# Eight layer stages on eight cores: how a stage's semaphores are cleared

## What was changed

The numbers of a stage's semaphores are sorted and joined into runs of consecutive numbers, and each run is cleared by one instruction that takes a range.

```diff
+def runs(numbers):
+
+    out = []
+    for n in sorted(numbers):
+        if out and out[-1][1] == n:
+            out[-1] = (out[-1][0], n + 1)
+        else:
+            out.append((n, n + 1))
+    return out
...
     def clear(self):
         for sem in Stage.CLEARED:
             self.nc.release_semaphore(sem)
         Stage.CLEARED = list(self.sems)
-        for sem in self.sems:
-            self.nc.gpsimd.sem_clear(sem)
+        for first, end in runs(sem.num for sem in self.sems):
+            self.nc.gpsimd.sem_clear(range(first, end))
```

## The computation

```python
x = _layernorm(x + part(x))   # the eight parts in this order, one stage each in the kernel
# a0  windowed attention with bond and damage logits, horizon 64
# m0  mixture of experts: softmax over the top 2 of 8, and a shared expert
# a1  causal attention, 16 heads
# m1  mixture of experts: softmax, then top 2 of 8, and a gated shared expert
# a2  l2norm(q) * sum(l2norm(k) * v)
# m2  mixture of experts: sigmoid, top 4 of 32
# a3  differential attention, 16 heads
# f3  two layers of local attention (window 64) and a gated feed-forward
```

## The kernel as it stood

| | us |
|---|---|
| median of 2 runs | 662.62 |
| the two runs | 654.97, 670.28 |
| the profiled execution | 649.03 |
| its span on the slowest core (core 4) | 647.3 |
| spans of the 8 cores | 642.2 to 647.3 |
| mean granted TensorE clock, core 4 | 0.950 |

### Profiler output for the unedited kernel

The page is one execution under the profiler, slowest core; times in us unless marked ns, Lnnn a source line. Parts: engine busy times, 40 slices in busy tenths (PEclk is TensorE's granted clock), DMA queues, the critical chain, the costliest instruction groups (busy, mean ns, idle before and its releaser), DMA issues. The chain is left out here.

```text
span 647.3 us, 9384 instructions; the slowest of 8 cores (642.2 to 647.3 us)
## 1 busy us (share of the span) xinstructions
PE 528.7 (82%) x3441; PEld 233.7 (36%) x3451; DVE 417.7 (65%) x675; ACT 366.9 (57%) x596; POOL 165.1 (26%) x143
## 2 busy tenths in 40 slices
PE   4845755947788998899899998899999888888775
PEld 2211111425334434343444433222222345654554
DVE  4999998863337762674444446999980676457642
ACT  3999999941333664323622223288887574357534
POOL 3989896700002110000000001011010044104410
PEclk9799996966899999999999999999999996999898
DMA  8500005115645000000480002300000071007100
GB/s 253 185 0 1 1 1 163 34 63 134 223 157 143 1 2 2 0 2 0 155 278 0 1 1 74 98 0 2 2 2 1 1 166 30 2 6 163 28 1 17
DMA packets 22333, 38.68 MB, mean 60 GB/s; under 512 B 1984, under 2 KB 16096, under 8 KB 21776
## 3 DMA queue, kind: packets, MB, share of 16 engines
q1 hardware_dynamic: 18064, 35.99, 18.9%
q10 hardware_dynamic: 4224, 2.10, 1.4%
HBM read 26.55 MB, written 5.24 MB: 49 GB/s over the span
## 5 line engine op out<-in xcount | busy, mean ns | idle before, releaser
L1666 ACT ACTIVATE a_ring<-a_ring 128x3840 f32<-128x3840 f32 (+3 forms) x30 | 101.8, 3452 | 1.9 <-DVE a_ring L1772 1.7
L1572 PE MATMUL PS<-a_ring,w_a_later 128*32 128x464 f32 (+3 forms) x512 | 65.6, 635 | 36.6 <-ACT a_ring L1666 32.2
L1772 DVE SCALAR_TENSOR_TENSOR a_ring<-a_a_pad,a_pos,PS 128x464 f32<-128x464 f32 (+3 forms) x128 | 82.9, 715 | 0.2
L1186 ACT ACTIVATE a_probs<-PS 128x512 f32<-128x512 f32 x128 | 67.0, 604 | 24.7 <-PE PS L1078 23.7
L1246 DVE TENSOR_REDUCE a_mx<-PS 128x2 f32<-128x1024 f32 x64 | 74.3, 1218 | 3.0 <-PE PS L1067 2.8
L503 ACT ACTIVATE m_silu<-PS 128x512 f32<-128x512 f32 x43 | 25.5, 597 | 65.8 <-PE PS L442 65.8
L587 DVE TENSOR_TENSOR m_prod<-m_silu,PS 128x512 f32<-128x512 f32 x43 | 29.5, 687 | 44.9 <-ACT m_silu L503 30.0
L1472 POOL TENSOR_TENSOR a_ring<-a_d_pad,a_d_own 128x1920 f32<-128x1920 f32 (+3 forms) x14 | 55.2, 3987 | 8.8 <-PE PS L1572 8.7
L1472 POOL TENSOR_TENSOR a_ring<-a_d_pad,Y 128x1856 f32<-128x1856 f32 (+3 forms) x12 | 46.3, 3888 | 14.2 <-ACT Y L1649 10.4
L442 PE MATMUL PS<-X,w_m 128*128 128x512 f32 x86 | 45.4, 610 | 1.8 <-ACT m_silu L503 1.8
L460 PE MATMUL PS<-m_hid,w_m 128*128 128x512 f32 x86 | 44.8, 602 | 1.6 <-DVE m_hid L600 1.0
(11 more groups left out here) (348 smaller groups left out, 928.0 us busy)
## 6 DMA issues: line engine op xcount, KB each, us to landing
w_m<-m_f_dram SPq DMA_DIRECT2D x1, 4640.0 KB, 17.7
w_f<-f_f_dram SPq DMA_DIRECT2D x1, 4427.0 KB, 21.0
f_crossed<-f_turned_qk SPq DMA_DIRECT2D x32, 128.0 KB, 2.4
w_m<-m_f_dram SPq DMA_DIRECT2D x1, 2692.5 KB, 18.9
scratch<-a_probs SPq DMA_DIRECT2D x8, 256.0 KB, 2.2
a_band<-scratch SPq DMA_DIRECT2D x8, 256.0 KB, 4.5
a_band<-scratch ACTq DMA_DIRECT2D x8, 256.0 KB, 5.7
f_v_even<-f_v SPq DMA_DIRECT2D x16, 128.0 KB, 2.4
```

The costliest lines, as they stand in the source:

```text
L1186: act.activation(probs[:, step % RING, j, :], PS[:, 4 + v % 3, :], ACT.Exp).then_inc(exped, 1)
L1572: mm = pe.matmul(PS[32 * c:32 * c + 32, bank, t0:], W[wname][:, 32 * k:32 * k + 32], data[:, n % RING, c, t0:], start=(k == 0), stop=(k == 3))
L1666: act.activation(both, both, ACT.Gelu).then_inc(gelu_done, 1)
L1772: m = dve.scalar_tensor_tensor(bond[:, n % RING, c, t0:], a_pad[:, g, d + t0:d + T], pos[:, d:d + 1], PS[:, OWN_A, t0:], ALU.add, ALU.subt ...
```

## A guess before measuring

It took the kernel, where the change acts, as bound by short chains at stage borders; 2.4 + 2.7 + 0.3 + 3.3 = 8.7 us off near 653 made 645.0 us likeliest, range 638.0 to 657.0.

## On the chip

The kernel now needs 1.0% less time.

| | before | after |
|---|---|---|
| median of runs, us | 652.02 (10 runs) | 645.67 (11 runs) |
| profiled execution, us | 649.03 | 645.59 |
| its slowest core | core 4, 647.3 | core 6, 643.8 |
| spans of its 8 cores | 642.2 to 647.3 | 637.2 to 643.8 |

The ratio is 0.9897, with a 95% interval of 0.9879 to 0.9916: 1.0% faster, or 6.7 us of 652.02 (the medians differ by 6.35). Executions in which the cores of one die ran longer at a lower granted clock are left out of the ratios, so this one stands on more and other runs than the two known beforehand.

A forecast was written before the change was run, and what follows sets the result against it.

The forecast's parts named there:

- What a clear costs: GpSimd at stage borders: first memset at 171.43 us, after more than 50 clears, so one costs about 0.08 us.
- That the numbers are mostly consecutive: Allocator's semaphore numbers: if mostly consecutive, a few clears per stage remain; if scattered, nothing changes, near 655 us.
- First expert stage: Routing starts at most about 3.4 us earlier, until TensorE's logits; TensorE recovers about 2.4, chiefly split weights and first silu.
- Second expert stage: Start of the second expert stage: same form as the first, about 2.7 us gained.
- Third expert stage: Start of the third expert stage: fewer clears precede and a sigmoid stands on the way, about 0.3 us gained.
- The attention stages do not wait for GpSimd's entry: Borders into the attention stages: they do not wait for GpSimd's entry; no gain counted there.
- The end: Last barrier: SyncE's 3.3 us wait, with only the last stage's over 50 clears left, should go entirely.
- the forecast's sum of 8.7 us: Whole kernel: gains at three expert stages and the end, 2.4 + 2.7 + 0.3 + 3.3 = 8.7 us, some 1.3%.
- The feared side: Eight borders: a ranged clear costing say 2 us beyond the singles, on the path, gives about 670 us; chance 0.03.

## Review

### Why the prediction came out

**The main cause.** The kernel went from 652.02 to 645.67 us (ratio 0.9897) because three waits behind GpSimd's queue of single semaphore clears ended earlier: VectorE's for GpSimd's two memsets at the first and the second expert stage (2.6 and 2.9 us of stage length) and SyncE's in the last barrier (3.1 us). With single clears kept and only those memsets moved to VectorE, the expert stages gained the same 2.6 and 2.9 us. With ranged clears behind the last stage alone, the end shrank by 3.1 us, and the expert stages took as long as before (ratio 0.9948). With ranged clears at just the three borders in question the ratio was 0.9878 (0.9847 to 0.991), the whole gain.

**What a clear costs.** The forecast took 0.08 us from a gap of about 4 us with more than 50 clears in it. Clearing every semaphore twice lengthened four waits by 0.071 to 0.074 us for each added clear, so the mechanism was right and the price about a tenth too high.

**That the numbers are mostly consecutive** was an assumption of the forecast; 290 clears became 13.

**First expert stage: 2.4 us expected, 2.6 measured on the median core.** The forecast let TensorE recover 2.4 of at most 3.4 us and gave no sum for it. The two waits of TensorE that it named, for the split weights and behind the first silu, were 1.84 and 0.29 us in this stage of the kernel before (timeline of core 4):

```profile
174.85 1.13 PE L442 MATMUL PS<-X,w_m 128*128 128x512 f32 x2 [0.29 <-ACT m_silu L503]
...
178.67 0.42 PE L479 MATMUL PS<-wb_const,m_parts 128*96 128x128 bf16 x4 [1.84 <-DVE m_parts L579]
```

They make 2.1, so that 2.4 came so near is in part luck. Nor is the gain a single number: it was 0.9, 2.6 or 3.4 us by core, and the granted clock at the stage's start (the share of TensorE's full speed that the chip allowed) goes with it. Three cores of the kernel after, in the stretch from 165 to 175 us (busy us and count by engine, granted clock, DMA share, GB/s):

```profile
core 0: us, PE busy (x) PEld busy (x) DVE busy (x) ACT busy (x) POOL busy (x), PEclk, DMA share, GB/s
165.00:175.00 10.00, 8.48 (x29) 4.33 (x30) 5.41 (x29) 3.80 (x7) 1.80 (x5) 1.00 0.89 329
...
core 1: us, PE busy (x) PEld busy (x) DVE busy (x) ACT busy (x) POOL busy (x), PEclk, DMA share, GB/s
165.00:175.00 10.00, 8.15 (x23) 4.32 (x23) 3.34 (x21) 4.76 (x9) 0.47 (x2) 0.83 0.47 145
...
core 6: us, PE busy (x) PEld busy (x) DVE busy (x) ACT busy (x) POOL busy (x), PEclk, DMA share, GB/s
165.00:175.00 10.00, 8.14 (x20) 4.27 (x19) 3.22 (x20) 4.16 (x8) 0.47 (x2) 0.67 0.63 171
```

They took 22.28, 23.09 and 24.77 us in the stage, with a granted clock over the whole of it of 1.00, 0.93 and 0.86. The same three pairs hold on all 32 cores of the four kernels in which VectorE did not wait behind the clears there (the kernel after, ranged clears everywhere but at the end, ranged clears at three borders, and the memsets moved to VectorE). With the clears one by one all eight cores took 25.66, though their clock in that stretch was 0.66 to 0.83. One core of the kernel with ranged clears behind the last stage alone had the full clock in this stage, and it took 25.66 us too:

```profile
core 6: us, PE busy (x) PEld busy (x) DVE busy (x) ACT busy (x) POOL busy (x), PEclk, DMA share, GB/s
168.98:194.64 25.66, 19.70 (x59) 8.43 (x60) 10.20 (x38) 8.58 (x15) 1.91 (x5) 1.00 0.70 240
```

So TensorE's slow start was hidden under VectorE's wait. Once that wait is gone, the projections at half clock come last, and what is gained depends on the clock. The granted value over these stretches is a mean of two levels, 0.5 and 1.0, as the passes show: in the kernel after, the f32 passes of this stage started 0.85 us apart at the lower and 0.43 us apart at the higher, and a pair took 1.91 or 1.02 us from start to end. The Trainium skill, "TensorE: Matmul & The Clock Gate", section "What's actually happening", names two states of TensorE's array, 1.2 GHz when it has been idle and 2.4 GHz when it has been busy; the two spacings, close to a factor of 2, agree.

**Second expert stage: 2.7 expected, 2.9 measured**, within 0.02 us on all cores, with the granted clock at 1.00 throughout. VectorE's wait at its start went from 4.5 us for the memsets to 1.6 us for the logits, and all of these 2.9 us arrived.

**Third expert stage: 0.3 expected, 0.0 measured.** The stage takes 75.2 us with the wait of 2.3 us for the memsets and without it. VectorE has to wait 2.1 us for the sigmoid anyway.

**The attention stages do not wait for GpSimd's entry:** so the forecast had it, and so it was. The second attention took 62.1 to 62.2 us on all eight cores before and on six after. On the other two it took 63.8, with a lower clock, and two cores took 63.7 and 63.8 with ranged clears behind the last stage alone.

**The end: 3.3 expected, 3.1 measured.** SyncE's wait in the last barrier went from 3.3 to 0.2 us, not to nothing, and its wait of 1.0 us for the store now ends the kernel.

**The step that failed** is the one that was not there: the forecast's sum of 8.7 us came out where the change acts (2.6 + 2.9 + 0 + 3.1 = 8.6, with misses of 0.2 to 0.3 us in the four terms that cancel), but the kernel gained 6.7 (0.9879 to 0.9916, or 5.5 to 7.9 us), and the forecast let every microsecond gained at a border reach the end. The time is that of the slowest core, too, and not of the median one: the slowest after the change gained only 0.9 us in the first expert stage, then 2.9 and 3.1, and lost 2.4 in the fourth attention against the slowest before. In the profiled executions the fourth attention went from 119.3 to 121.75 us and the last stage from 130.2 to 131.8 on the median core. In the attention this goes with TensorE's clock. From 410 to 430 us core 6 of the kernel after:

```profile
410.00:430.00 20.00, 17.94 (x108) 4.28 (x109) 17.16 (x18) 11.95 (x24) 1.29 (x5) 0.83 0.00 1
```

and core 4 of the kernel before, which never fell there:

```profile
410.00:430.00 20.00, 17.81 (x114) 4.70 (x115) 19.43 (x19) 11.12 (x22) 2.05 (x8) 1.00 0.00 1
```

On all 48 cores of the kernels before and after and of the four runs that ranged only some of the clears or moved the memsets, this stage took 119.3 to 119.4 us where the granted clock over the whole of it was 1.00, 120.5 to 120.8 at 0.99 and 121.7 to 121.9 at 0.97. The long form comes without the change too: one core of eight had a long stage before, six of eight after, but also four of eight in the run where only the clears behind the last stage were ranged, and one to three of eight in the three other runs with shorter expert stages. With all borders before it unchanged it came on half of the cores, so it varies from core to core and execution to execution by itself, and the change isn't needed for it; whether the change makes it more frequent, one profiled execution each can't tell. The last stage is less clear, as length and clock go together only loosely there: core 4 of the kernel before took 131.6 us at a granted 0.95 over the stage, core 6 of the kernel after 132.1 at 0.91, and with ranged clears at three borders one core took 130.5 at 0.92. Its median was 130.2 and 130.7 us in the two kernels whose expert stages were unchanged, and 131.3 to 132.2 in the four whose expert stages were shorter. That its clock falls more when it starts earlier would fit this, but with every semaphore cleared twice it began 9 us or more later and took 131.4 to 134.2 us on six cores, also longer (the other two had run at a granted 0.83 for a long stretch before it). No run was made that shifts its start alone, so the cause stays open. That the forecast time of 645.0 came within 0.7 us all the same is luck, because two slips ran against this one: it set the time before at 653 instead of the 652.02 measured, and rounded 653 less 8.7, which is 644.3, up to 645.0.

**The feared side.** The forecast had a ranged clear of 2 us or more as the way to a slower kernel. With one ranged clear in place of 52 single ones, GpSimd's first memset came 0.31 us behind TensorE's first matmul where it had come 3.99 us behind, so a ranged clear costs well under that.

### What to carry to other kernels

Bookkeeping that the profile doesn't count as busy shows as idle time ended by "issue"; count the instructions that stand in that gap and see who waits for the first real instruction behind them. Only the gaps that something waits behind are worth closing: here three of eight, and moving the awaited memsets off the queue gave as much at the expert stages as shortening the queue. When a wait on a short chain goes, look at what ran beneath it, as TensorE's slow start at half clock did here, and take as gain only the distance to that.

### What the hardware showed unexpectedly

- A single semaphore clear on GpSimd takes 0.071 to 0.074 us, so 52 to 56 of them at one border make about 4 us. With one ranged clear in place of 52, the first instruction behind it came 0.31 us after TensorE's first of the stage, against 3.99 us.
- The stage lengths fall into a few values rather than spread: the first expert stage after took 22.28, 23.1 or 24.77 us, the fourth attention 119.3 or 120.5 to 121.9. Which one a core gets goes with the granted clock: 1.00, 0.93 or 0.86 over the first, and 1.00 or 0.97 to 0.99 over the second. With single clears, the first took 25.66 us at any of these clocks.
- With an added wait of 3.7 us at its start, a stage was up to 5.7 us longer; on one such core the granted clock was 0.66 in the ten microseconds after it.
